# A mask made with an affine select on GpSimd, and a block solve spread over five tiles instead of four

## The edit

The mask is no longer a constant that is loaded and added. GpSimd runs an affine select over the decay's rows, in place in the projection stage: where the column is at least the partition the value stays, elsewhere it becomes -1e30. The constant, its buffer, its load and its semaphore go. In the projection stage the 31 steps of each group are spread over five values of n (6 to 10 and 12 to 16): the first one gets only 2 steps, in its last portion, and the other four get 7, 7, 7 and 8. GpSimd's transposed copy for group 0 moves from n = 10 to n = 11. The DMA queue's program keeps the order of its other transfers. The steps of the delta stage's own solve are not changed.

```diff
@@ -218,7 +217,6 @@
                 sp.dma_start(w_qkv[:, :, j * HW:(j + 1) * HW],
                              a[w].rearrange("(k p) m -> p k m", p=P)).then_inc(qkv_loaded[j], 16)
             sp.dma_start(cumul[:], a["mask_incl"]).then_inc(g_loaded, 16)
-            sp.dma_start(mask_far[:], a["mask_far"]).then_inc(mask_loaded, 16)
             sp.wait_ge(grow_ready, 1)
             sp.dma_start(grow_dram, grow[:]).then_inc(grow_stored, 16)
             sp.wait_ge(grow_stored, 16)
@@ -266,6 +264,8 @@
             for n in range(DECAYS):
                 load_gates(n)
             for n in range(NT + LAG):
+                if n == 12:
+                    store_solved(0)
                 if 1 <= n <= NT:
                     store_qkv(n - 1)
                 if n >= LAG:
@@ -273,9 +273,9 @@
                     if n - LAG + DECAYS < NT:
                         load_gates(n - LAG + DECAYS)
                 if n in (5, 11):
-                    load_blocks(n // 6)
-                if n in (11, 17):
-                    store_solved(n // 6 - 1)
+                    load_blocks(n // 11)
+                if n == 17:
+                    store_solved(1)
             for u in range(SLOTS):
                 sp.wait_ge(qkv_stored[u], 16 * (NT // SLOTS))
                 sp.wait_ge(block_stored[u], 16 * NB * (NT // 4))
@@ -347,9 +347,11 @@
 
             def solve_part(n, part):
                 g, turn = divmod(n - 6, 6)
-                if not 0 <= g < 2 or turn > 3:
+                if not 0 <= g < 2 or turn > 4:
                     return
-                lo, hi = (0, 2, 5, 7, 9, 12, 15, 17, 20, 23, 25, 28, BS - 1)[3 * turn + part:3 * turn + part + 2]
+                lo, hi = (0, 0, 0, 2, 4, 7, 9, 11, 14, 16, 18, 21, 23, 26, 28, BS - 1)[3 * turn + part:3 * turn + part + 2]
+                if lo == hi:
+                    return
                 if lo == 0:
                     if g:
 
@@ -420,17 +422,16 @@
 
             def far(n):
                 pool.wait_ge(gb_loaded[n % DECAYS], 16 * (n // DECAYS + 1))
-                nc.gpsimd.tensor_tensor(decay[n % DECAYS][:], decay[n % DECAYS][:],
-                                        mask_far[:].unsqueeze(1).broadcast_to([P, H, P]), ALU.add).then_inc(far_ready, 1)
-
-            pool.wait_ge(mask_loaded, 16)
+                nc.gpsimd.affine_select(decay[n % DECAYS][:], decay[n % DECAYS][:], [[0, H], [1, P]], ALU.is_ge, SHUT,
+                                        base=0, channel_multiplier=-1).then_inc(far_ready, 1)
+
             far(0)
             for n in range(1, NT + 1):
                 unit(n - 1)
                 if n < NT:
                     far(n)
-                if n in (10, 16):
-                    pool.wait_ge(step_done, 2 * (BS - 1) * (n // 6))
+                if n in (11, 16):
+                    pool.wait_ge(step_done, 2 * (BS - 1) * (n // 5 - 1))
                     if n == 16:
 
                         pool.wait_ge(solved_stored, 32)
@@ -1121,8 +1122,8 @@
                 if n:
 
                     pool.wait_ge(attn_ready, 2 * n)
-                nc.gpsimd.tensor_tensor(decay[:], gb[n % 2][:], mask_far[:].unsqueeze(1).broadcast_to([P, H, P]),
-                                        ALU.add).then_inc(far_ready, 1)
+                nc.gpsimd.affine_select(decay[:], gb[n % 2][:], [[0, H], [1, P]], ALU.is_ge, SHUT,
+                                        base=0, channel_multiplier=-1).then_inc(far_ready, 1)
 
             def k_decayed(n):
                 pool.wait_ge(kt_loaded[n % 2], 16 * (n // 2 + 1))
@@ -2205,8 +2206,6 @@
     row, colm = i[:, None], i[None, :]
     c = {"ident": np.eye(P), "mask_incl": row <= colm, "mask_strict": row < colm}
 
-    c["mask_far"] = np.where(row <= colm, 0.0, SHUT)
-
     c["order"] = np.tile(np.arange(NE, 0, -1), (P, 1))
     c["edges"] = np.tile(P * np.arange(NT), (P, 1))
     c["index"] = np.tile(np.arange(TILES), (P, 1))
```

More of the change, by code:

```diff
@@ L121, in solve_steps, with project_stage @@
         dve.tensor_tensor(upper[:, 0:i, i:BS], upper[:, 0:i, i:BS], prod, ALU.subtract).then_inc(step_done, 1)
-def project_stage(nc, a, ident, x_rows, scalars, mask_far, scratch):
+def project_stage(nc, a, ident, x_rows, scalars, scratch):
     x_all = x_rows[:, :, 0:D]
@@ L172, in project_stage @@
         x_loaded = [sem(f"x_loaded{i}") for i in range(4)]
-        ln_loaded, wg_loaded, g_loaded, mask_loaded = (
-            sem(c) for c in ("ln_loaded", "wg_loaded", "g_loaded", "mask_loaded"))
+        ln_loaded, wg_loaded, g_loaded = (sem(c) for c in ("ln_loaded", "wg_loaded", "g_loaded"))
         qkv_loaded = [sem(f"w_{c}_loaded") for c in "qkv"]
@@ L567, in _, with delta_stage @@
                     key_products(m)
-def delta_stage(nc, a, ident, x_rows, x1_all, scalars, mask_far, ffn_weights, scratch):
+def delta_stage(nc, a, ident, x_rows, x1_all, scalars, ffn_weights, scratch):
     qkv_dram, grow_dram, kt_dram, at32_dram, at64_dram, blocks_dram, solved_dram = (
@@ L2260, in program @@
         with ExitStack() as until_ffn:
-            mask_far = keep(until_ffn, "mask_far", [P, P])
             scalars = keep(until_ffn, "scalars", [P, NT, NSC, H])
-            project_stage(nc, a, ident, x_rows, scalars, mask_far, scratch)
+            project_stage(nc, a, ident, x_rows, scalars, scratch)
             ffn_weights = {name: keep(until_ffn, f"ffn_{name}", shape) for name, shape in FFN_SHAPES.items()}
             x1_all = keep(until_ffn, "x1_all", [P, NT, D])
-            delta_stage(nc, a, ident, x_rows, x1_all, scalars, mask_far, ffn_weights, scratch)
+            delta_stage(nc, a, ident, x_rows, x1_all, scalars, ffn_weights, scratch)
             ffn_stage(nc, ident, x_rows, x1_all, ffn_weights)
```

## The computation

```python
q = l2norm(silu(n @ Wq)); k = l2norm(silu(n @ Wk)); v = silu(n @ Wv)
beta = sigmoid(n @ Wb); alpha = sigmoid(n @ Wa)
# for each token t and head:
kS = k_t @ S
S = a_t * (S - b_t * outer(k_t, kS)) + b_t * outer(k_t, v_t)
o_t = S.T @ q_t
```

## The kernel as it stood

| | us |
|---|---|
| median of 3 runs (lowest, highest) | 1168.94 (1165.8, 1170.18) |
| the profiled execution: its own time | 1174.81 |
| its span in the profile | 1173.0 |
| TensorE busy (share of the span) | 1006.6 (86%) |
| VectorE busy | 618.5 (53%) |
| ScalarE busy | 460.0 (39%) |
| GpSimd busy | 379.9 (32%) |
| projection stage: last VectorE operation ends, delta stage begins | 286.28, 300 |

### Profiler output for the unedited kernel

The page is one execution under the profiler, slowest core; times in us unless marked ns, Lnnn a source line. Parts: engine busy times, 40 slices in busy tenths (PEclk is TensorE's granted clock), DMA queues, the critical chain, the costliest instruction groups (busy, mean ns, idle before and its releaser), DMA issues. The chain is left out here.

```text
span 1173.0 us, 19182 instructions
## 1 busy us (share of the span) xinstructions
PE 1006.6 (86%) x6743; PEld 794.7 (68%) x6744; DVE 618.5 (53%) x1498; ACT 460.0 (39%) x1007; POOL 379.9 (32%) x253
## 2 busy tenths in 40 slices
PE   5999889784499999999989998698696608999996
PEld 5555545453499999999979997677575505667664
DVE  4233795596178687735422222166877322555554
ACT  4677565453254545545424443144142101212210
POOL 1377457554342533615300001340411050112112
PEclk9999899898599999999989999799897658999998
DMA  5256656556896746556100000950000470101000
GB/s 186 81 222 211 209 165 238 167 190 202 257 285 199 232 140 187 165 172 202 31 1 2 1 1 1 363 173 7 0 0 1 138 257 25 31 29 34 29 29 1
DMA packets 109267, 142.60 MB, mean 122 GB/s; under 512 B 61441, under 2 KB 85252, under 8 KB 107014
## 3 DMA queue, kind: packets, MB, share of 16 engines
q1 hardware_dynamic: 107318, 137.35, 37.0%
q0 software_dynamic: 1872, 4.22, 1.0%
HBM read 91.22 MB, written 51.22 MB: 121 GB/s over the span
## 5 line engine op out<-in xcount | busy, mean ns | idle before, releaser
L513 PE MATMUL pj_p<-pj_w_qkv,pj_n_t 128*128 128x512 f32 x384 | 175.5, 608 | 1.2 <-ACT pj_act L472 1.2
L513 PEld LDWEIGHTS pj_p<-pj_w_qkv,pj_n_t 128*128 128x128 f32 x384 | 73.1, 197 | 82.0 <-issue 78.8
L472 ACT ACTIVATE pj_act<-pj_p 128x512 f32<-128x512 f32 x96 | 54.9, 594 | 87.3 <-PE pj_p L513 87.2
L1959 PE MATMUL ex_h_ps<-expert_w,ex_x_t 128*128 x184 | 86.0, 612 | 1.6 <-issue 1.0
L1978 PE MATMUL ex_y_ps<-ex_w,ex_h_t 128*128 x368 | 85.0, 385 | 2.2 <-DVE ex_h_t L2134 2.2
L1978 PEld LDWEIGHTS ex_y_ps<-ex_w,ex_h_t 128*128 128x128 f32 x368 | 69.4, 193 | 11.7 <-issue 2.9
L416 POOL TENSOR_TENSOR pj_rn<-pj_rn,pj_half 128x16 f32<-128x16 f32 x16 | 46.9, 2929 | 87.1 <-DVE pj_rn L383 86.9
L2134 DVE TENSOR_SCALAR ex_h_t<-ex_ht,ex_b_now 128x128 f32<-128x128 f32 x184 | 49.7, 343 | 35.0 <-PE ex_ht L1970 32.1
L1205 PEld LDWEIGHTS ff_f<-ff_h_t,ffn_W 128*128 128x128 f32 x512 | 62.2, 199 | 2.1 <-ACT ff_h_t L1231 1.3
L1241 ACT ACTIVATE ff_g_t<-ff_f,ffn_b 128x128 f32<-128x128 f32 x128 | 36.6, 368 | 68.0 <-PE ff_f L1205 68.0
L1205 PE MATMUL ff_f<-ff_h_t,ffn_W 128*128 128x128 f32 x512 | 62.4, 282 | 0.9 <-ACT ff_h_t L1231 0.9
(11 more groups left out here) (283 smaller groups left out, 2209.7 us busy)
## 6 DMA issues: line engine op xcount, KB each, us to landing
qkv_dram<-pj_act SPq DMA_DIRECT2D x16, 1536.0 KB, 7.7
pj_decay<-grow_dram SPq DMA_DIRECT2D x16, 512.0 KB, 4.7
kt_dram<-pj_k_t SPq DMA_DIRECT2D x16, 512.0 KB, 6.0
dl_q_in<-qkv_dram SPq DMA_DIRECT2D x16, 512.0 KB, 4.2
dl_gb<-grow_dram SPq DMA_DIRECT2D x16, 512.0 KB, 5.2
dl_k_t<-kt_dram SPq DMA_DIRECT2D x16, 512.0 KB, 6.8
dl_v_in<-qkv_dram SPq DMA_DIRECT2D x16, 512.0 KB, 4.1
expert_w<-in_ffn_W SPq DMA_DIRECT2D x8, 1024.0 KB, 12.2
```

Of the source, the lines that this page charges most:

```text
L472: nc.scalar.activation(act[:, n % SLOTS, j * 512:(j + 1) * 512], proj[(6 * n + c) % 4][:], ACT.Silu).then_inc(act_ready, 1)
L513: last = nc.tensor.matmul(proj[(6 * n + c) % 4][:], n_t[:, n, k, :], w_qkv[:, k, j * 512:(j + 1) * 512], start=(k == 0), stop=(k == KD - 1))
L1959: last = nc.tensor.matmul(ps_h[i][:], x_t[:, k, :], w1[:, ds(e, 1), k, i * 512:(i + 1) * 512].rearrange("p o f -> p (o f)"), start=(k == 0 ...
```

## On the chip

The kernel now needs 1.6% less time.

| | before | after |
|---|---|---|
| median (4 runs each), us | 1168.07 (1165.8 to 1170.18) | 1149.67 (1149.19 to 1150.79) |
| ratio after / before, 95% interval | | 0.9844 [0.9823, 0.9865] |
| the profiled execution's span, us | 1173.0 | 1147.8 |
| the delta stage begins at, us | 300.04 | 280.96 |
| GpSimd busy, us | 379.9 | 339.9 |

The kernel is 18.4 us faster by the medians, and the delta stage begins 19.1 us earlier. The spans differ by 25 us, but the profiled execution of before was one of the longer ones: 1174.81 us against a median of 1168.07.

The account below looks back on a forecast made before the run. VectorE was taken to set the projection stage's pace where the block solve runs, TensorE until tile 5. Savings of 13 and 3 us less 5 left 11; the select's 3 made 14: 1155 us, 1139 to 1167 holding it 8 times in 10.

Parts of the forecast that it names:

- Moving the two waits saves 13 us: Projection stage: VectorE's waits for blocks and stored solution (9.96, 13.84 us), put behind key copies and reduction, save 13 us.
- those two tiles: Projection-stage tiles where VectorE waits for the blocks and the stored solution; they exceed 13 us by 7.9 and 11.6 us.
- The spread over five tiles saves 3 us, and costs 5 with the tail: Block solve: seven steps per heavy tile instead of eight save about 3 us; added tile and tail lose about 5.
- The tail: Projection stage's end: group two's last steps hold up last key copies and stores; with the added tile, about 5 us lost.
- The select is 0.4 us shorter, 3 us in all: GpSimd's mask: select estimated 0.4 us shorter than the addition, in some eight stalled tiles, 3 us more saved.
- In the delta stage nothing: Delta stage: TensorE hardly waits for GpSimd there, so nothing was counted for the select.

## Afterwards

### Why the prediction was right, and where its terms were not

The prediction said 1155 us, 14 us less; it was 1149.67, 18.4 less. The direction, the stage and the engine that sets the pace were right. The shares were not: the gain of the waits' place was put too high, those of the fifth tile and of the select too low. That the total came within 5 us is in part luck, since these errors made up for each other.

**The main cause.** In the tiles that bear the block solve VectorE sets the pace of the projection stage, and the time of those tiles fell in two ways of about equal size. First, the mask. A solve step that comes while GpSimd masks the decay waits for it, and the same step took 1.14 us instead of 2.41 once the mask was a select of 1144 ns instead of an addition of 2407 ns. With that alone, in the projection stage, the kernel took 1159.51 us against 1165.96 (ratio 0.9936 [0.9912, 0.9959]): 6.5 us less by the medians, 7.5 by the ratio. Second, the schedule. Spread over five tiles with the starts moved, and with the addition kept, it took 1158.72 us (0.9925 [0.9901, 0.9949]), 7.2 us less by the medians, 8.7 by the ratio. Together that is 14 to 16 of the 18.4 us. The select in the delta stage alone measured 0.998 [0.9962, 0.9999], 2 us or nothing; the rest is not resolved.

**"Moving the two waits saves 13 us": mis-sized, and the step that failed.** With the start of each group (its waits and clears) put back ahead of the copies of the transposed keys, which TensorE needs, and all else kept, the kernel took 1151.55 us (0.9876, where the kernel after has 0.9844): with five tiles the place of the waits is worth 2 to 4 us. With four tiles, the schedule from which the prediction counted, moving them took the kernel from 1159.51 us (0.9936) to 1152.07 (0.9868), 6 to 8 us once the select in the delta stage is allowed for: still about half of the 13. I took the time by which those two tiles exceeded 13 us for a cost of the waits. But TensorE goes on for a while when VectorE waits: it idled 2.41 us behind group 0's wait of 10.06 (and 5.96 behind group 1's of 13.73). And the wait also put off GpSimd's next normalization, which then fell beside VectorE's own idle time and key copies and not beside the steps. With the waits moved, two steps of some 0.25 us stood behind GpSimd's normalization and mask for 3.24 and 1.02 us, and the key copies after them came no earlier: from the key copies ahead of group 0's solve to those of its second tile it is 28.7 us with the waits moved and 28.6 with them ahead, both with five tiles.

**"The spread over five tiles saves 3 us, and costs 5 with the tail": too low, a gain where a loss of 2 was put.** With the waits ahead in both, and the select in the projection stage, four tiles took 1159.51 us and five 1151.55 (the select in the delta stage may be up to 2 of these 8). With the waits already moved, as the prediction counted, it was 1152.07 us (0.9868) against 1149.67 (0.9844), 2 to 3 us, which the intervals do not set clear of nothing. The added tile did bear stalls, as forecast, but it also had idle time of VectorE to give, which the sum did not count. Over the six tiles around group 0, with the waits moved, five tiles instead of four took VectorE's idle time from 21.76 to 16.21 us and its busy time from 62.87 to 67.30; with the waits ahead, from 23.82 to 18.36 and from 62.42 to 65.01. The tail did lose, 3.4 us from the key copies of n = 15 to the delta stage (269.20 to 300.04 before, 246.71 to 280.96 after: 30.8 and 34.3 us), against the 5 that I had put there for it and the added tile together.

**"The select is 0.4 us shorter, 3 us in all": too small.** It was put level with GpSimd's copy of 1985 ns, which also reads one tensor; it measured 1144 ns, 1.26 us less than the addition. The prediction counted some eight stalled tiles; the old schedule has six, which make 7.6 us where 6.5 to 7.5 were timed, and in the new one seven tiles stand behind it. The Trainium skill, in "GPSIMD Engine Reference", section "Engine selection", says that GpSimd is about half as fast as VectorE on elementwise operations with two inputs and roughly at line rate with one. No run here has the mask on VectorE; on GpSimd itself the trace goes the way of that rule for the select with one input (1144 ns against the addition's 2407), but not for the copy with its transposed reading (1985 ns), which I had taken as the nearest row.

**"In the delta stage nothing": holds, or nearly.** 0.998 with an interval that ends at 0.9999.

**Not counted at all: TensorE's clock.** Rows of its key products, 16 to a row (start, duration, operation, [idle before, releaser]). Before the change:

```profile
109.05 1.95 PE L548 MATMUL pj_kk<-pj_k_t 128*128 128x128 f32 x16
...
125.38 3.78 PE L548 MATMUL pj_kk<-pj_k_t 128*128 128x128 f32 x16 [3.20 <-DVE pj_k_t L371]
...
156.84 2.05 PE L548 MATMUL pj_kk<-pj_k_t 128*128 128x128 f32 x16 [2.47 <-DVE pj_k_t L371]
...
173.22 3.79 PE L548 MATMUL pj_kk<-pj_k_t 128*128 128x128 f32 x16 [3.15 <-DVE pj_k_t L371]
```

After it:

```profile
161.65 2.05 PE L549 MATMUL pj_kk<-pj_k_t 128*128 128x128 f32 x16 [1.39 <-DVE pj_k_t L373]
...
177.03 3.12 PE L549 MATMUL pj_kk<-pj_k_t 128*128 128x128 f32 x16 [2.16 <-DVE pj_k_t L373]
```

And with the select in the delta stage alone, its projection stage as before:

```profile
124.69 2.05 PE L548 MATMUL pj_kk<-pj_k_t 128*128 128x128 f32 x16 [3.44 <-DVE pj_k_t L371]
```

After idle times of 3.20 and 3.15 us the 16 products took 3.78 and 3.79 us instead of 1.95, at a granted clock of 0.50 (125.40 to 128.90 and 173.30 to 176.80): the lower of the clock's two levels, 1.2 instead of 2.4 GHz. After 1.39 us they took 2.05, after 2.16 us 3.12. But it does not go by the idle time alone: after 2.47 us in the trace of before, and after 3.44 us in the other trace of the same stage, they took 2.05. So a late key copy can cost TensorE a stretch at the lower level on top of its idle time, and may not. Around group 0 TensorE was busy 84.17 us before and 79.96 after, for the same work, and no term of the sum held that; but the second trace of the old projection stage shows 80.51 us there. Nearly all of the 4.2 us thus belongs to the one execution of before, and that the change gave clock back is not shown.

### What to carry to other kernels

An engine's wait is not worth its length: ask how long the engine behind it goes on without it, and what the work that is moved will meet at its new place. Where one engine's operations hold up another's, shorten the one that holds (here the mask, by a select that reads one tensor), and count its stalls in the trace, one by one. Two remedies for the same loss need not add up: moving the waits took 6.3 us off the stage, the fifth tile 4.2, and both together 8.5. And one trace is one execution: two traces of the same projection stage differed by 3 us and by 3.7 us of TensorE's busy time, so a small term is read against both.

### What the runs showed of the hardware

The stalls of VectorE go by GpSimd's operation. GpSimd's timeline after the change, in the first solve tile:

```profile
123.32 2.90 POOL L418 TENSOR_TENSOR pj_rn<-pj_rn,pj_half 128x16 f32<-128x16 f32 x1 [5.33 <-DVE pj_rn L385]
126.30 3.61 POOL L420 TENSOR_TENSOR pj_act<-pj_act,pj_rn 128x2048 f32<-128x2048 f32 x1
129.87 1.10 POOL L425 TENSOR_SCALAR_AFFINE_SELECT pj_decay<-pj_decay 128x1024 f32<-128x1024 f32 x1
```

and VectorE's steps beside it:

```profile
124.53 0.21 DVE L118 TENSOR_TENSOR pj_outer<-pj_blocks,pj_upper 128x31 f32<-128x31 f32 x1
...
125.01 0.22 DVE L118 TENSOR_TENSOR pj_outer<-pj_blocks,pj_upper 128x60 f32<-128x60 f32 x1
```

During the power operation (123.32, 2.90 us) the steps took 0.21 and 0.22 us, not held up at all. Beside the normalization (126.30, 3.61 us) and the select (129.87, 1.10 us) they took 3.24 and 1.02 us, ending with them. A product of a tensor in PSUM with one in SBUF (L400) that also fell into the normalization took 0.41 us, as such products do elsewhere:

```profile
126.45 0.41 DVE L400 TENSOR_TENSOR pj_a_low<-pj_kk,pj_decay 128x256 f32<-128x256 f32 x1
126.78 3.24 DVE L118 TENSOR_TENSOR pj_outer<-pj_blocks,pj_upper 128x87 f32<-128x87 f32 x1
130.05 1.02 DVE L121 TENSOR_TENSOR pj_upper<-pj_upper,pj_outer 128x87 f32<-128x87 f32 x1
```

The Trainium skill, in "SBUF — State Buffer", section "Who interferes with whom", says that a VectorE instruction with two SBUF inputs contends with a GpSimd instruction that reads SBUF, and that the one that comes second blocks until the first is done. The traces agree for the normalization, the addition and the select, and for the product with one input in PSUM, which was not held up. They do not agree for the power operation, which reads SBUF and held nothing up; there the measurement decides.
